# The last two stages of a layer in one block, with the third stage's first product ahead of the second's last context

### What does this kernel compute?

```python
x = x + attn(layernorm(x))   # 16 heads of 16, 4 key/value heads of 16 and 64, rotary, softmax
x = x + ffn(layernorm(x))

# attn
ctx = softmax(q k^T / 4) v                  # 1024 values of each row
out = ctx @ W_out + b_out
# ffn: base matrix, a shared low-rank path, 6 routed low-rank paths of which 2 count
gates = softmax(x @ W_router + b_router)
w = gates, but zero outside the 2 largest
out = x @ W_base + b_base + (x @ A_s) @ B_s + sum_e w[e] * (x @ A_r[e]) @ B_r[e]
```

### What was edited?

The second and third block become one, so that the engines no longer meet between them. TensorE makes the first product of set 0 in front of the last unit's context. The last sums go to bank 1 in place of 3, and the first of the five last tiles to bank 0 in place of 2; the other four stay in 4 to 7, so that set 0's product can stand in banks 2 and 3. The transposes of set 2 move in between the last quarter's products. VectorE does set 0's gates, with the addition of the first of the last tiles among them, ahead of the last quarter's additions; ScalarE does step 0 between inverting the last sums and going on. The products of sets 1 and 2 wait for the additions that free their banks.

```diff
-        bank_last = (2, 4, 5, 6, 7)
+        bank_last = (0, 4, 5, 6, 7)
...
+            def bank_sums(pb):
+                return bank_den if pb < BLOCKS - 1 else bank_ht
...
 # gpsimd
                 divide(BLOCKS - 1)
                 low_context(BLOCKS - 1)
+                for k in range(SETS + 1):
+                    step(k, k % 2)
...
 # tensor (first_products and step stood in the third block)
+                def first_products(k, q):
+                    pe.wait_ge(c_xts, FREE + k + 1)
+                    if k == 0:
+                        pe.wait_ge(weights_in, 16 * nweights)
+                        pe.wait_ge(consts, nconsts)
+                        pe.wait_ge(b_added, halves(BLOCKS - 1, 1))
+                        pe.wait_ge(b_log, BLOCKS - 1)
+                        pe.wait_ge(b_max, UNITS)
+                    if k in (1, 2):
+                        pe.wait_ge(b_added, halves(BLOCKS - 1, 1) + 1 + 2 * k)
+                    for u in range(FSET):
+                        if k >= ff_sets:
+                            pe.wait_ge(c_y, FSET * (FREE + k - ff_sets) + u + 1)
+                        for c in range(DC):
+                            mm = nc.tensor.matmul(paths(k, u)[:, 0:NF],
+                                                  xhat_t[:, FSET * q + u, c, :],
+                                                  wf[:, c, :], start=(c == 0), stop=(c == DC - 1))
+                    mm.then_inc(c_ff, 1)
+                def step(k, q):
...
+                    if k > 0 and real(k + 2):
+                        set_transpose(pe, k + 2, q)
...
+                    if n == UNITS - 1:
+                        first_products(0, 0)
                     context(n)
...
                 last = range(BLOCKS, BLOCKS + QUAD + 1)
+                pe.wait_ge(b_exp1, sums(UNITS - 2))
                 sum_keys(BLOCKS - 1)
-                pe.wait_ge(b_added, halves(BLOCKS - 1, 1))
+                pe.wait_ge(c_xts, FREE + 2)
+                pe.wait_ge(b_ctx_low, BLOCKS - 1)
+                for part in range(QUAD):
+                    mm = products(bank_last[0], last[0], part, part == 0, part == QUAD - 1)
+                mm.then_inc(b_proj, 1)
                 pe.wait_ge(b_exp2, 2 * UNITS)
-                pe.wait_ge(b_ctx_low, BLOCKS - 1)
-                for pb in last:
+                for pb in last[1:]:
                     if bank_last[pb - BLOCKS] == bank_ctx:
                         pe.wait_ge(b_ctx, BLOCKS)
-                    for part in range(QUAD):
-                        if pb == last[0] or part < QUAD - 1:
-                            mm = products(bank_last[pb - BLOCKS], pb, part, part == 0, part == QUAD - 1)
-                    if pb == last[0]:
-                        mm.then_inc(b_proj, 1)
+                    if pb == last[3]:
+                        pe.wait_ge(b_added, halves(BLOCKS - 1, 1) + 1)
+                        set_transpose(pe, 2, 0)
+                    for part in range(QUAD - 1):
+                        products(bank_last[pb - BLOCKS], pb, part, part == 0, False)
                 pe.wait_ge(b_ctx_low, BLOCKS)
                 for pb in last[1:]:
                     products(bank_last[pb - BLOCKS], pb, QUAD - 1, False, True).then_inc(b_proj, 1)
+                for k in range(SETS + 1):
+                    step(k, k % 2)
...
 # scalar, in step(k, q)
+                    if k == 0:
+                        high_context(BLOCKS - 1)
                     if real(k + 2):
                         set_copy(act, k + 2, q)
...
                 invert(BLOCKS - 1)
-                high_context(BLOCKS - 1)
+                step(0, 0)
+                for k in range(1, SETS + 1):
+                    step(k, k % 2)
...
 # vector, in step(k, q), behind the reciprocal of the gates' sums
+                    if k == 0:
+                        dve.wait_ge(b_proj, halves(BLOCKS - 1, 1) + 1)
+                        add_output(bank_last[0], BLOCKS)
...
+                dve.wait_ge(weights_in, 16 * nweights)
+                step(0, 0)
-                for pb in range(BLOCKS, BLOCKS + QUAD + 1):
+                for pb in range(BLOCKS + 1, BLOCKS + QUAD + 1):
                     dve.wait_ge(b_proj, halves(BLOCKS - 1, 1) + pb - BLOCKS + 1)
                     if pb == BLOCKS + QUAD:
                         dve.wait_ge(b_added, halves(BLOCKS - 1, 1) + 1)
                     add_output(bank_last[pb - BLOCKS], pb)
+                for k in range(1, SETS + 1):
+                    step(k, k % 2)
...
-        with nc.Block() as block:
```

More of the change, by code:

```diff
@@ L718, in set_transpose, with paths @@
             mm.then_inc(c_xt, 1)
+        def paths(k, u):
+            return ps[:, bank_ff + FSET * (k % ff_sets) + u, :]
         with nc.Block() as block:
@@ L811, in _ @@
                         fetch_kv(sp, pb // 2 + KRING - 1)
+                for q in range(2):
+                    sp.sem_inc(c_stored[q], 1)
+                with rounds(nc, sp, SETS, 2) as k2:
+                    for q in range(2):
+                        k = k2 + q
+                        sp.wait_ge(c_y, FSET * (FREE + k + 1))
+                        sp.sem_inc(apart, 1)
+                        sp.dma_start(out_t[:, bass.ts(k, FSET), :], y[:, q]).then_inc(c_stored[q], 16)
+                for q in range(2):
+                    sp.wait_ge(c_stored[q], 1 + 16 * SETS // 2)
             @block.gpsimd
             def _(pool):
+                def step(k, q):
+                    if real(k + 4):
+                        set_rstd(pool, k + 4, q)
                 def new_shift(pb):
@@ L892, in _, with step @@
                 pe.sem_inc(c_out, FSET * FREE)
+                def first_products(k, q):
[16 more added lines that the diff above has]
+                    mm.then_inc(c_ff, 1)
+                def step(k, q):
+                    if real(k - 1):
+                        pe.wait_ge(c_hw, 2 * k)
+                        pe.wait_ge(c_hts, FREE + k - 1)
+                        if k == 1:
+                            pe.wait_ge(b_log, BLOCKS)
+                        for f in range(FSET):
+                            mm = nc.tensor.transpose(ps[0:NLR + 1, bank_ht, f * P:(f + 1) * P],
+                                                     hw[:, 1 - q, f, :], id32[:, :])
+                        mm.then_inc(c_ht, 1)
+                    if k > 0 and real(k + 2):
+                        set_transpose(pe, k + 2, q)
+                    if real(k - 1):
+                        pe.wait_ge(c_hts, FREE + k)
+                        for f in range(FSET):
+                            mm = nc.tensor.matmul(paths(k - 1, f)[:, 0:D], hw_t[:, 1 - q, f, :],
+                                                  wlr[:, :], start=False, stop=True, skip_group_check=True)
+                            mm.then_inc(c_out, 1)
+                    if real(k + 1):
+                        first_products(k + 1, 1 - q)
                 def scores_max(j):
@@ L958, in sum_keys @@
                     for h in range(2):
-                        mm = nc.tensor.matmul(ps[h * DV:(h + 1) * DV, bank_den, 0:HT // 2], ones[:, 0:DV],
+                        mm = nc.tensor.matmul(ps[h * DV:(h + 1) * DV, bank_sums(pb), 0:HT // 2], ones[:, 0:DV],
                                               key_sums[:, pb % 2, h, :], start=True, stop=True)
@@ L1027, in _, with step @@
                     act.sem_inc(done, FREE)
+                def step(k, q):
+                    if real(k - 1):
+                        act.wait_ge(c_ht, FREE + k)
+                        act.wait_ge(c_out, FSET * (FREE + k - 2))
+                        nc.scalar.copy(hw_t[:, 1 - q].rearrange("p f n -> p (f n)"),
+                                       ps[0:NLR + 1, bank_ht, 0:FSET * P]).then_inc(c_hts, 1)
+                    if real(k):
+                        act.wait_ge(c_shifted, k + 1)
+                        nc.scalar.activation(lexp[:, q], lexp[:, q], ACT.Exp).then_inc(c_exp, 1)
+                    if k == 0:
+                        high_context(BLOCKS - 1)
+                    if real(k + 2):
+                        set_copy(act, k + 2, q)
+                    if real(k + 3):
+                        for u in range(FSET):
+                            set_norm(act, k + 3, 1 - q, u)
                 def sum_exp(j):
@@ L1059, in invert @@
                         act.wait_ge(b_norm, pb - 1)
-                    nc.scalar.activation(inverse[:, pb % 2, :], ps[:, bank_den, 0:HT // 2], ACT.Ln).then_inc(b_log, 1)
+                    nc.scalar.activation(inverse[:, pb % 2, :], ps[:, bank_sums(pb), 0:HT // 2], ACT.Ln).then_inc(b_log, 1)
                     act.wait_ge(b_log, pb + 1)
@@ L1118, in _, with add_paths, step @@
                 dve.sem_inc(c_y, FSET * FREE)
+                def add_paths(k, q, u):
+                    dve.wait_ge(c_out, FSET * (FREE + k) + u + 1)
+                    nc.vector.tensor_tensor(y[:, q, u, :], xs[:, FSET * k + u, :],
```

(143 more changed lines are left out.)

### What did one profiled run look like?

One profiled execution on the slowest core, in us unless ns is written; L12 is line 12 of the kernel. 1 busy time (PEld: TensorE's weight loads), 2 busy tenths in 40 slices (PEclk: granted clock), 3 DMA queues, 4 the chain that ended last, 5 costly groups with the idle time before them and its releaser, 6 DMA issues. The chain is left out here.

```text
span 1212.8 us, 19600 instructions
## 1 busy us (share of the span) xinstructions
PE 1162.6 (96%) x5896; PEld 498.3 (41%) x5896; DVE 841.9 (69%) x1239; ACT 984.6 (81%) x2041; POOL 818.7 (68%) x844
## 2 busy tenths in 40 slices
PE   6885989999999999999999999999999999999897
PEld 5872223333333333333333333333333333333664
DVE  5877656777777777777777777777777777773586
ACT  4545788898999899988988888998899988898242
POOL 5871987777777777777777777777777777778220
PEclk9995999999999999999999999999999999999999
DMA  8853111111111111111111111111111111100011
GB/s 270 264 170 107 30 39 31 42 42 41 42 42 42 41 42 41 39 39 40 35 38 36 41 39 41 42 42 41 42 42 42 42 41 40 30 3 2 18 62 61
DMA packets 58361, 66.17 MB, mean 55 GB/s; under 512 B 25249, under 2 KB 35730, under 8 KB 58258
## 3 DMA queue, kind: packets, MB, share of 16 engines
q1 hardware_dynamic: 57698, 64.15, 19.0%
q10 hardware_dynamic: 560, 0.79, 0.2%
HBM read 49.17 MB, written 15.73 MB: 54 GB/s over the span
## 5 line engine op out<-in xcount | busy, mean ns | idle before, releaser
L1123 DVE TENSOR_REDUCE negm<-ps 128x1 f32<-128x1024 f32 x512 | 625.3, 1223 | 291.3 <-PE ps L916 291.3
L845 POOL TENSOR_TENSOR key_sums<-key_sums,probs 128x512 f32<-128x512 f32 x384 | 491.3, 1279 | 220.2 <-ACT probs L1085 210.4
L1085 ACT ACTIVATE probs<-ps 128x512 f32<-128x512 f32 x1024 | 559.1, 604 | 78.3 <-PE ps L931 72.9
L944 PE MATMUL ps<-probs,values 128*64 128x512 f32 x2048 | 552.7, 618 | 1.1 <-ACT probs L1085 0.8
L1035 ACT ACTIVATE ps<-ps,negm 128x1024 f32<-128x1024 f32 x256 | 279.7, 1093 | 12.9 <-DVE negm L1123 12.9
L916 PE MATMUL ps<-k,q 48*128 48x512 f32 x1024 | 258.9, 506 | 20.4 <-ACT ps L1035 17.3
L916 PEld LDWEIGHTS ps<-k,q 48*128 48x128 f32 x1024 | 97.2, 188 | 431.1 <-issue 250.6
L931 PE MATMUL ps<-q,k 50*128 50x512 f32 x1024 | 209.6, 405 | 1.1 <-ACT probs L1085 1.0
L944 PEld LDWEIGHTS ps<-probs,values 128*64 128x64 f32 x2048 | 107.3, 135 | 160.8 <-ACT probs L1085 94.2
L968 PE MATMUL ps<-wo_h,late 128*128 128x256 f32 x512 | 124.2, 308 | 0.0
L842 POOL TENSOR_TENSOR key_sums<-probs 128x512 f32<-128x512 f32 x64 | 81.7, 1276 | 54.1 <-ACT probs L1085 54.1
(11 more groups left out here) (88 smaller groups left out, 891.0 us busy)
## 6 DMA issues: line engine op xcount, KB each, us to landing
q<-qk_parts SPq DMA_DIRECT2D x384, 64.0 KB, 2.4
qk_parts<-late SPq DMA_DIRECT2D x16, 512.0 KB, 3.3
k<-qk_parts SPq DMA_DIRECT2D x64, 128.0 KB
k<-qk_parts SPq DMA_DIRECT2D x64, 64.0 KB
q<-shift_rows SPq DMA_DIRECT2D x256, 2.0 KB
out_dram<-values SPq DMA_DIRECT2D x16, 256.0 KB, 2.1
xs<-in_L_attn_x_dram SPq DMA_DIRECT2D x7, 512.0 KB, 5.3
probs<-in_x_dims_dram SPq DMA_DIRECT2D x5, 512.0 KB, 4.3
```

The costliest lines, as they stand in the source:

```text
L845: nc.gpsimd.tensor_tensor(total, total, new, ALU.add).then_inc(b_sum, 1)
L944: mm = nc.tensor.matmul(ps[h * DV:(h + 1) * DV, bank_ctx, :], values[:, rows, g * DV:(g + 1) * DV], probs[:, n % RING, h, :], start=(kt == ...
L1085: nc.scalar.activation(probs[:, n % RING, h, :], ps[:, bank_scores(n, h), :], ACT.Exp).then_inc(b_exp2, 1)
L1123: nc.vector.tensor_reduce(negm[:, pb % 4, j % TPB:j % TPB + 1], ps[:, bank:bank + 2, :], AX.XY, ALU.max, negate=True).then_inc(b_max, 1)
```

### How fast was the old version?

| | us |
|---|---|
| time, median of 3 runs | 1212.89 (1212.85 to 1215.37) |
| the profiled execution: its own time | 1215.03 |
| its span in the profile | 1212.8 |
| PE busy | 1162.6 (96%) |
| ACT busy | 984.6 (81%) |
| DVE busy | 841.9 (69%) |
| POOL busy | 818.7 (68%) |

### What was predicted before the run?

TensorE was taken to set the time around the change: 2.75 + 0.78 + 0.86, about 4.4 us, plus 1.65 for the clock, minus 0.5 for additions, gives 5.5 us gained: 1207.4 us, between 1206.0 and 1210.3.

### Did it help?

New time over old: 0.996, so close to no change.

| | before | after |
|---|---|---|
| time, median | 1213.24 us (1212.85 to 1216.27, 7 runs) | 1209.88 us (1207.01 to 1210.99, 7 runs) |
| ratio, 95% interval | | 0.996 (0.9948 to 0.9972) |
| the profiled execution: its own time | 1215.03 | 1207.01 |
| its span | 1212.8 | 1205.0 |
| PE busy | 1162.6 | 1159.3 (96%) |

The ratio is a gain of 0.4%, 4.9 us of 1213.24 (3.4 to 6.3); the medians alone lie 3.4 us apart, the means 4.8.

What follows compares the result with a forecast made beforehand.

Steps and rivals of the forecast that it cites:

- the two waits: At the seam of the two stages, TensorE waits 0.78 us for the last probabilities and 1.95 us for the last key sums.
- the product would fill the waits almost exactly: Ahead of the last context, the third stage's first product, 2.75 us, was to fill TensorE's first two waits, 2.73 us.
- the last sums would start when GpSimd is done: Behind the moved product, the last key sums still start near 1124.5; the chain to the last low part should hardly move.
- a wait of 0.86 us for the first hidden values: At the seam, TensorE's wait for set 0's gated hidden values, 0.86 us, goes as gates run under the last products.
- the border of the blocks: Between the second and third block, TensorE's standstill of 0.78 us was to fall away.
- the four waits of the kernel before: TensorE's standstills at the seam: 0.78 us for probabilities, 1.95 for key sums, 0.78 at the border, 0.86 for hidden values.
- half the clock behind the waits: Behind the first two waits, the granted clock is 0.50 for 3.30 us; with them filled, the work takes 1.65 us less.
- the sum: Over the seam, 4.4 us from product and waits plus 1.65 for the clock minus 0.5 for additions: 5.5 us gained.
- The half microsecond taken off for additions on VectorE: At the last quarter, additions hold up the second product, whose banks are the last quarter's: 0.5 us taken off the gain.
- The slower way: At the last quarter, a late exponential delays VectorE's gates and additions; TensorE waits for banks, ending at 1215.4 us; slower 0.03.

### Why was the prediction right, and where its steps missed?

The main cause of the gain (1209.88 us after 1213.24, a ratio of 0.996): the third stage's first product, 2.78 us on TensorE, now stands where TensorE had been idle for 2.73 us, so that it takes no time of its own, keeps the clock up, and lets VectorE compute the first gates under the last products. The stretch from the last context but one to the first transposed hidden values went from 21.75 us to 15.89, in two traces of the changed kernel alike. Kernels with parts of the change split the 5.86 us; each step is a difference of two traces, one of each kernel:

| step | the stretch, us | gain |
|---|---|---|
| before | 21.75 | |
| one block, order of work as before | 21.22 | 0.53 |
| the same, with unused matmuls in the two waits | 19.74 | 1.48, the clock |
| the same, the real product behind the last sums, VectorE and ScalarE in the order of the change | 18.39 | 1.35 |
| the change: the real product in the waits, once | 15.89 | 2.50 |

The 1.35 us are the wait for the first gates, 1.29 us in the kernel of the row above, which ends when the gates are computed under the last products. The 2.50 us are the product, 2.78 us by its row, which is no longer made behind the sums once the one in the waits counts. The clock was at 1.00 in the last three kernels.

Point by point:

- That the product would fill the waits almost exactly and that the last sums would start when GpSimd is done: right. The last key sums moved by 0.06 us against the start of the stretch, the last low part by 0.1 us.
- That a wait of 0.86 us for the first hidden values would go because their gates are computed under the last products: right; no wait of TensorE is left there.
- That the border of the blocks was worth 0.78 us: as a term of its own too large. With the border taken away alone the stretch lost 0.53 us, since the transposes of set 2, which stood between two products, no longer cover part of the chain through the gates, and the wait for it grew from 0.86 to 1.29 us. 0.78 less these 0.43 is 0.35; the other 0.18 us are not accounted for. With the product moved as well that wait is gone, and the 0.78 us count in full: the four waits of the kernel before, 4.37 us, and the 1.48 us of the clock make 5.85, which fits the 5.86.
- That half the clock behind the waits cost 1.65 us: the size was right (1.48 and 1.69 in two pairs of traces), but not that it is always so, which the sum took for granted. With the waits left standing the clock fell in four traced executions out of five; with something in the waits it fell in none of four. A kernel with the product behind the waits took 18.39 us for the stretch in one execution and 20.08 in another, with the same waits of 0.78 and 1.99 us. The Trainium skill, "TensorE: Matmul & The Clock Gate", Part 1, What's actually happening, states that the point at which the clock rises once matmuls have begun varies between runs of the same kernel. These traces show the like for the fall: in the two of the kernel before it came 1.45 and 1.60 us after the last sums had begun.
- The half microsecond taken off for additions on VectorE that hold up the second set's product, for which no row stood: it did not come. That product starts at 1130.24, while the last matmul before it starts at 1130.07 and takes 0.28 us, so there is no gap. The four additions, 1.50 us from 1129.31 on, ran beside matmuls.
- Not in the sum: the last stage gave back 0.5 to 0.9 us. From the first transposed hidden values to the end it took 71.44 and 71.27 us before and 72.17 and 71.93 after. Of this, 0.27 us lie in one step, from the tenth set to the eleventh, which takes 4.70 us in both traces after and 4.34 and 4.35 before: there VectorE stands still for 0.42 and 0.41 us ahead of an instruction of the layer norm, with nothing in the profile that it waited for, and the gates come late. The rest lies in the last set, where TensorE waits 2.08 us for the gates: the closing matmuls took 1.87 and 1.70 us before and 2.08 us in both traces after, and the granted clock of the last 10 us was 0.75 and 0.77 before, 0.67 and 0.73 after. Why either differs stays open. That this loss and the half microsecond above nearly cancel is luck.
- The slower way, that VectorE's gates would come late and hold up the last quarter's additions, did not happen: ScalarE's exponential for the gates ran at 1123.39, right behind the inversion of the sums.

So 5.5 us were forecast for all of it. From the third kept context (the third copy of an attention context out of PSUM by VectorE, some 165 us into the kernel) to the end of the span, which leaves out the start, the kernel took 1047.55 and 1047.33 us before and 1042.31 and 1041.83 after, on average 5.4 us less. The median of the first comparison, 1209.88 us, is 2.5 us over the 1207.4 forecast; five more runs of the same program had a median of 1207.38, between 1206.81 and 1211.26, so that it is luck too that this one meets the forecast so closely. The spread is that of the start, which the change does not touch: up to the third kept context the execution took 162.69 us in one trace of the changed kernel and 167.37 in another (165.25 and 166.37 in two of the kernel before). The late one has a granted clock of 0.91 and 0.80 in 120 to 140 and 140 to 165 us, the early one 1.00 in both; whether the clock is the cause or goes along with it was not tested.

### What carries over to other kernels?

Work of the next stage that is ready early can be worth most in the waits ahead of a stage's last dependent steps: here it was paid for in idle time, kept TensorE's clock up, and started the next chain on the other engines sooner. Removing the border between two blocks gave 0.53 us here by itself; what it permits gave ten times that. When a change acts on a few microseconds of a long kernel, measure the stretch in the traces between two fixed instructions: here it repeated to 0.01 us wherever the clock did the same, while whole executions of one program spread by 4 to 6 us.

### What did the runs show of the hardware that was not expected?

Behind two standstills of TensorE, 0.78 us and 1.95 or 1.99 us, with a context of 1.08 us between them, the clock fell to 1.2 GHz for 3.4 us in four traced executions of five. It did not fall at once: it came 1.25 to 1.6 us after the work had begun again. With unused matmuls in the standstill it did not fall in two executions of two, and one kernel with 2.79 us more work was 1.48 us quicker over the stretch, one execution of each compared. A lower clock in the first 165 us goes with a start that scatters by 4.7 us between executions of one program.
